# A third input buffer for the layer norm of a macaron transformer layer

## The diff under test

`ln_transpose` gets a parameter `nx`, the number of buffers for the input tiles. Its default is 3; stage 2 passes 2. The place of each load in the program does not change. The third buffer takes 8 KB per partition.

```diff
         def ln_transpose(al, srcs, xnT, bxnT, TT_loc, tok_dst=None,
-                         nxn=3):
+                         nxn=3, nx=3):
...
                 s_x = [a2(nc.sbuf_tensor(uname("lnx"), [128, H], F32))
-                       for _ in range(2)]
+                       for _ in range(nx)]
...
-                bx = [Buf("lnx0"), Buf("lnx1")]
+                bx = [Buf(uname("lnx")) for _ in range(nx)]
...
                 def xload(ti):
-                    em.dma("dA", s_x[ti % 2][:, :], tiles[ti],
-                           writes=[bx[ti % 2]])
+                    em.dma("dA", s_x[ti % nx][:, :], tiles[ti],
+                           writes=[bx[ti % nx]])
...
-                    Xh, BXh = s_x[tj % 2], bx[tj % 2]
+                    Xh, BXh = s_x[tj % nx], bx[tj % nx]
...
-                        X, BX = s_x[ti % 2], bx[ti % 2]
+                        X, BX = s_x[ti % nx], bx[ti % nx]
...
                 g_ln = ln_transpose(a2, [(dx1, 0, nT)], xnT, bxnT, TT,
-                                    tok_dst=dxn2, nxn=2)
+                                    tok_dst=dxn2, nxn=2, nx=2)
```

## The program it belongs to

```python
def _layernorm(x, axis=-1, eps=1e-5):
    m = jnp.mean(x, axis=axis, keepdims=True)
    v = jnp.var(x, axis=axis, keepdims=True)
    return (x - m) / jnp.sqrt(v + eps)

# x: (4, 4096, 2048) float32; the FFN has 8192 inner channels, weights 0..255 minus 128, scaled
x = x + 0.5 * ffn(_layernorm(x))      # (silu(x @ Wg.T) * (x @ Wu.T)) @ Wd.T
x = x + attn(_layernorm(x))           # gated linear attention, output gate, projection
x = x + 0.5 * ffn(_layernorm(x))
return x
```

## The kernel as it stood

| | before |
|---|---|
| time, median of 2 runs | 7503.7 us (7502.06 to 7505.34) |
| the profiled execution, its own time | 7539.26 us |
| its span (core 4, the slowest) | 7537.9 us |
| mean granted TensorE clock, cores 0 to 3 / 4 to 7 | 0.939 / 0.934 (medians) |
| TensorE (PE) busy | 6468.0 us, 86% |
| VectorE (DVE) busy | 1109.8 us, 15% |
| ScalarE (ACT) busy | 1525.4 us, 20% |
| chain that ended last: PE / DMA / DVE / ACT | 81% / 7% / 4% / 4% |

### One profiled run, no edit

How to read it: one execution, slowest core, us unless ns; L and a number is a source line. 1 busy time by engine, 2 the same in 40 slices (tenths; PEclk the granted TensorE clock), 3 DMA queues, 4 the chain that set the end, 5 groups by cost and what they waited for, 6 DMA issues and landing times.

```text
span 7537.9 us, 79085 instructions; the slowest of 8 cores (7486.7 to 7537.9 us)
## 1 busy us (share of the span) xinstructions
PE 6468.0 (86%) x31474; PEld 3056.8 (41%) x32084; DVE 1109.8 (15%) x1467; ACT 1525.4 (20%) x1498; POOL 283.5 (4%) x363
## 2 busy tenths in 40 slices
PE   2599999999969989935758974799999999699899
PEld 1244444444434434412343432344444444244344
DVE  2211111111100000021053323111111111000000
ACT  3222322222230020022141012122222222300200
POOL 0000000000000000000000000000000000000000
PEclk9799999999989999967868986999999999899998
DMA  2033333322134444444313441111111111344443
GB/s 79 34 89 91 89 92 89 94 91 74 38 99 115 115 129 112 106 135 130 118 37 126 131 131 67 34 37 40 38 38 40 38 38 40 95 115 115 125 110 87
DMA packets 730406, 640.80 MB, mean 85 GB/s; under 512 B 565824, under 2 KB 606912, under 8 KB 717248
## 3 DMA queue, kind: packets, MB, share of 16 engines
q10 hardware_dynamic: 573120, 250.64, 13.0%
q1 hardware_dynamic: 106768, 212.54, 9.3%
q0 software_dynamic: 50160, 172.51, 7.8%
HBM read 473.61 MB, written 163.05 MB: 84 GB/s over the span
## 4 chain that ended last, share of the span: by engine, by line
PE 81%; DMA 7%; DVE 4%; ACT 4%; issue 3%; DVEq 0%; ACTq 0%; SPq 0%; POOL 0%; POOLq 0%
PE pG L127 48%; PE pD L553 24%; PE pGo L1130 3%; PE pWg L127 2%; ACT wdsb L532 2%; PE pGo L127 1%; DMA gwi<-gwig 1%; DMA xn2tok<-lnxn 1%; DMA lnx<-x_own 1%; DVE lnst L253 1%; DMA wigb<-wbfa 1%; DMA lnx<-x2s 1%; DVE lnxn L293 1%; DVE s_S L983 0%; ACT silu L413 0%
## 5 line engine op out<-in xcount | busy, mean ns | idle before, releaser
L553 PE MATMUL pD<-wdsb,hts 128*128 128x512 bf16 x8278 | 1862.2, 386 | 218.6 <-DMA hts<-h4s 209.1
L127 PE MATMUL pG<-xn1T,wbf 128*128 128x512 bf16 (+1 forms) x10048 | 1884.7, 347 | 55.3 <-ACT silu L413 24.0
L127 PE MATMUL pG<-xn3T,wbf 128*128 128x512 bf16 x8026 | 1769.0, 380 | 51.5 <-ACT silu L413 23.0
L553 PEld LDWEIGHTS pD<-wdsb,hts 128*128 128x128 bf16 x8448 | 837.6, 99 | 1242.8 <-issue 355.0
L127 PEld LDWEIGHTS pG<-xn1T,wbf 128*128 128x128 bf16 x10240 | 915.2, 98 | 1024.2 <-issue 70.1
L127 PEld LDWEIGHTS pG<-xn3T,wbf 128*128 128x128 bf16 x8192 | 800.2, 98 | 1019.8 <-issue 65.0
L413 ACT ACTIVATE silu<-pG,s_gs 128x512 bf16<-128x512 f32 (+1 forms) x576 | 375.4, 652 | 2781.3 <-PE pG L127 2776.3
L419 DVE SCALAR_TENSOR_TENSOR hsb<-pG,s_us,silu 128x512 bf16<-128x512 f32 (+1 forms) x576 | 406.7, 706 | 3352.7 <-PE pG L127 3344.3
L305 PE MATMUL pT<-s_ident,lnxn 128*128 128x128 bf16 x800 | 93.3, 309 | 523.8 <-DVE lnxn L293 523.8
L383 ACT ACTIVATE wbf<-wraw 128x2048 bf16<-128x2048 uint8 x256 | 479.0, 1899 | 133.5 <-DMA wraw<-wg 131.1
L532 ACT ACTIVATE wdsb<-wdu 128x8192 bf16<-128x8192 uint8 x32 | 222.1, 7016 | 935.1 <-issue 875.5
(11 more groups left out here) (107 smaller groups left out, 1509.6 us busy)
## 6 DMA issues: line engine op xcount, KB each, us to landing
hts<-h4s ACTq DMA_DIRECT2D x264, 512.0 KB, 4.0
h4s<-hsb POOLq DMA_DIRECT2D x64, 544.0 KB, 5.3
wraw<-wg SPq DMA_DIRECT2D x128, 256.0 KB, 2.8
wraw<-wu SPq DMA_DIRECT2D x128, 256.0 KB, 2.9
wdu<-wd SPq DMA_DIRECT2D x32, 1024.0 KB, 5.8
wigb<-wbfa SPq DMA_DIRECT2D x64, 512.0 KB, 3.6
h4s<-hsb POOLq DMA_DIRECT2D x64, 512.0 KB, 4.8
wbfa<-cab POOLq DMA_DIRECT2D x48, 512.0 KB, 5.3
```

The lines of the kernel that those rows point to most:

```text
L127: ins = self.nc.tensor.matmul(out_ap, l, r, start=(k == 0), stop=last)
L553: last_ins = nc.tensor.matmul(pD[sl][:, tg * 512:(tg + 1) * 512], HB[:, il * 128:(il + 1) * 128], s_wd[:, ic * HH + tg * 512: ic * HH + (t ...
```

## On the chip

The kernel now needs 0.81% less time.

The change makes the kernel a little faster: the ratio of its time to that of the kernel before is 0.9919, with a 95% interval of 0.9897 to 0.9942. The ratio alone would make that 61 us, but the single times scatter, and their middle values show the size best. Five executions of the kernel after took 7445.3, 7451.0, 7452.3, 7452.4 and 7461.0 us, and those of the kernel before lie around 7505 us (7501.8 to 7512.3 us, one at 7543.1 us), so about 53 us are gone.

The account below looks back on a forecast made before the run. The prediction took TensorE to be bound by the layer norm's chain in stages 1 and 3; 13 x 1.65 + 12 x 1.7 = 42 us off 7503.7 us gave 7462 us, range 7446 to 7482 us.

Parts of the forecast that it names:

- the layer norm sets TensorE's pace there: Stages 1 and 3: a chain of about 10 us per tile paces TensorE's transposes, so all 42 us saved reach the end.
- 13 landings in stage 1 and 12 in stage 3: Exposed loads by program order, 7 + 3 + 3 and 7 + 3 + 2; loads in flight over a matmul burst are hidden.
- the head then starts as soon as VectorE has copied the tile before: Stage 1: data there at about 108.45 us, VectorE's copy ending at 108.47 us, so the next reduction starts then.
- less idle time might lower the granted clock elsewhere: Strongest way to end slower: 1% on TensorE's 6468 busy us costs 65 us against 42 saved, giving 7527 us.
- What a landing is worth: Saving per exposed landing with a third buffer: about 1.65 us in stage 1, the full 1.7 us in stage 3.
- the time of issue: Stage 1: load still queued behind ScalarE's exponential (began 103.27 us, took 0.20 us), so issue moves from 105.26 to about 103.55 us.
- the forecast's 1.71 us: How much earlier the load is issued, from 105.26 to about 103.55 us, given in the prediction as 1.7 us.
- the two waits priced: VectorE's idle time before the next head: 1.69 us in stage 1 and 2.51 us in stage 3.

## Review

### Why the prediction was right, and where it was too small

The forecast was about 42 us less, 7462 us with a range of 7446 to 7482 us. Measured were 7445 to 7461 us, about 53 us less, and a ratio of 0.9919 (0.9897 to 0.9942).

The main cause of the outcome: ScalarE no longer waits for VectorE to have scaled tile ti before it asks for tile ti+2. The load starts 2.0 us earlier, and its landing no longer holds up the next head, the sum over the new tile with which VectorE begins a round of the layer norm. With three buffers but this wait put back, the kernel took 7503.7 us (median of its undisturbed executions) and the ratio was 0.9995; with the wait gone, its rounds fell from 10.44 to 8.47 us in stage 1 and from 10.65 to 8.62 us in stage 3.

- That the layer norm sets TensorE's pace there, so that all of it reaches the end: right. The rounds lost 25.6 + 24.4 = 50.0 us, TensorE's wait ahead of its transposes lost 26.1 + 23.3 = 49.4 us, and the time some 53 us. The remaining 3 us are less than the 16 us over which these executions of the kernel after spread, and no run here assigns them.
- That 13 landings in stage 1 and 12 in stage 3 hold up a head: right. Before the change every head of those rounds waited 1.5 us or more, and after it the mean wait was 0.03 us in stage 1 and 0.10 us in stage 3. With the third buffer in stage 1 alone about half of the gain was there (24 us), and VectorE's waits for the tiles of stage 3 (`x2s`) stayed at 60.4 us, 59.5 us in the kernel before.
- That the head then starts as soon as VectorE has copied the tile before, so that VectorE's own chain is the next bound: right. Most rounds measured 8.2 us, and with the load put first in the round, 9.9 us ahead of its use, they stayed at 8.20 us.
- That less idle time might lower the granted clock elsewhere and cost 65 us: it didn't. The dies' medians were 0.939 and 0.934 before and 0.941 after, and one matmul of the gate and up projections took 347 ns in stage 1 before and after, and 380 and 379 ns in stage 3. With the wait put back the profile gave 0.939 and a span of 7485 to 7489 us on both dies.
- What a landing is worth, 1.65 us in stage 1 and 1.7 us in stage 3: the term that was mis-sized. It measured 1.97 and 2.03 us, and 25 of them make the 8 us between 42 and 50. The main fault is the time of issue. The load was thought to be asked for when ScalarE's exponential had ended, 1.7 us earlier; it was asked for 0.01 us after the exponential's start, 1.98 us earlier. Take the 25 waits of the kernel before (mean of 8 cores) and let each shrink by what the earlier issue gives at most: with the forecast's 1.71 us they give 42.1 us, the forecast; with 1.98 us they give 45.2 us. So it did no harm to the sum that the two waits priced were single ones, a short one in stage 1 (1.69 us, where the mean was 1.93 us) and a long one in stage 3 (2.51 us, mean 2.06 us). Two smaller parts make up the rest. The idle time that went is 48.2 us, 3 us more than 45.2: some seven waits on a core were longer than 1.98 us, and most of the excess did not come back. This one of the kernel before is such a wait:

```profile
209.32 2.29 DVE L253 TENSOR_REDUCE lnst<-lnx 128x1 f32<-128x2048 f32 x1 [3.06 <-DMA lnx<-x_own]
```

The load of that tile took 6.2 us to land before (core 4) and 4.8 us after; why is not shown. And almost 2 us come from rounds that are shorter by more than their idle time, as the reduction now starts 0.08 us before the copy ahead of it has ended (107.22 us against 106.61 + 0.69 = 107.30 us).

The Trainium skill, in "DMA: Bandwidth & Descriptors", section "Rules for kernel authors", advises for overlapping a DMA with compute to issue it early and to wait on its semaphore late. The traces agree, with its limit beside it: an issue 2.0 us earlier brought 50 us over 25 loads, and 4.8 us more of lead (9.9 us instead of 107.22 - 102.11 = 5.1 us) brought 2 us.

### What to carry to other kernels

A third input buffer pays when the load for it is asked for by an engine that would otherwise stand waiting, in its own queue, for the last reader of the buffer; look in the timeline at what the issue stands behind, and at whether the engine that uses the data is idle just before it (1.69 us here). The gain ends where the chain of the engines themselves begins: here at 8.20 us a round, and loads issued 4.8 us earlier still brought 2 us in 25 rounds.

Price a wait that recurs over all its occurrences, each at the smaller of two numbers: the wait, and how much earlier the load can start. Here that gives 42 us with the 1.7 us that were assumed and 45 us with the 1.98 us that were measured, where 50 us came; so look for the instruction that the issue really stands behind, and whether it has to end first. The count of rounds comes from the program's order, and it must agree with the count of the waits.

### What the runs showed of the hardware that was not expected

ScalarE's queue issues a DMA while the instruction ahead of it is still running: after the change the load was asked for at 102.11 us, with the exponential running from 102.10 to 102.30 us. Nothing in the load depended on that exponential. With the load put first in the round it was asked for at 83.50 us, while ScalarE's copy out of PSUM ran from 83.43 to 84.45 us.

The landings of the 1 MB loads scatter: the 25 exposed ones of core 4 took 4.7 to 6.4 us before the change. Compared with the quickest landings that lengthened a mean round by 0.3 us in stage 1 and 0.5 us in stage 3 (idle time of 1.93 and 2.06 us before the head, where the shortest of a core was 1.6 us). After the change only 0.03 and 0.10 us of idle time were left. The first round after each burst of matmuls is long for another reason, which no run here shows: 9.3 us in stage 1 against 8.2 us, even with the load put first.
